# Issue steps of two attention pipelines set anew

## What was changed

Numbers in the tables of steps are altered in both pipelines; no operation is added or taken away. In `group_split`, the moved weight splits are looked up as (group, part) with part 0 or 1; the entry (2, 1) becomes (2, 2). An entry that matches no part has no effect, and the part then goes by `W_SPLIT`, which puts group 2's part 1 at step -13 + 14 = 1. `at` gives group 0 the steps of `AT_START`, group 1 those of `AT_SECOND` where it has one. `STAT` is issued from group 4 on only. The names in `ADD_ON_VECTOR` are head rounds whose rope sum is done by VectorE instead of GpSimd.

```diff
--- before.py
+++ after.py
@@ -239,22 +239,22 @@
     LAG = 2
     PRODUCT = {**{0: -12, 1: -11, 2: -10, 3: -9, 4: -8, 5: -7}, "is": "PRODUCT"}
     COPY = {**{0: -11, 1: -10, 2: -9, 3: -8, 4: -7, 5: -6}, "is": "COPY"}
-    STAT = {**{0: -10, 1: -7, 2: -6, 3: -5}, "is": "STAT"}
+    STAT = {**{0: -10, 1: -8, 2: -6, 3: -5}, "is": "STAT"}
     NORM = {**{0: -8, 1: -5, 2: -4, 3: -3}, "is": "NORM"}
     ROPE = {**{0: -8, 1: -4, 2: -3, 3: -2}, "is": "ROPE"}
     TURN = {**{0: -6, 1: -3, 2: -2, 3: 0}, "is": "TURN"}
     SPLIT = {**{0: -5, 1: -2, 2: -1, 3: 1}, "is": "SPLIT"}
-    AT_START = {"PRODUCT": (-12, -11, -10, -9, -8, -7), "COPY": (-11, -10, -9, -8, -7, -6), "STAT": (-9, -7, -6, -5), "NORM": (-7, -6, -5, -4), "ROPE": (-8, -6, -5, -4), "TURN": (-7, -5, -4, -1), "SPLIT": (-5, -4, -3, 0)}
+    AT_START = {"PRODUCT": (-12, -11, -10, -9, -8, -7), "COPY": (-11, -10, -9, -8, -8, -6), "STAT": (-9, -7, -6, -4), "NORM": (-7, -6, -5, -4), "ROPE": (-8, -6, -5, -4), "TURN": (-7, -5, -4, -1), "SPLIT": (-5, -4, -3, 0)}
     AT_SECOND = {"PRODUCT": {4: -7, 5: -6}, "COPY": {4: -6, 5: -5}}
-    V_SPLIT, V_LOW, W_SPLIT, W_AT_START, W_MOVED = -2, -1, (-15, -13), (-12, -11), {(1, 1): -4, (2, 1): 3}
-    ADD_ON_VECTOR = (0, 2)
+    V_SPLIT, V_LOW, W_SPLIT, W_AT_START, W_MOVED = -2, -1, (-15, -13), (-12, -9), {(1, 1): -4, (2, 2): 3}
+    ADD_ON_VECTOR = (1, 3)
     AT_ONCE, LAST_IN_SCORES = 4, 2
     O_MUL, O_ADD = 11, 12
     LATE_MUL = {46: (4, 0), 47: (4, 1), 49: (5, 0), 50: (5, 1), 53: (6, 0), 54: (6, 1), 60: (7, None)}
     LATE_ADD = {48: 4, 51: 5, 55: 6, 61: 7}
-    X2_STATS, X2_NORMED, X2_TURNED, X2_COPIED = 38, 40, 41, 42
-    MASK_FIRST, NO_PRODUCTS = (1, 6), TILES * (NGR - 1) - 6
-    KEY_GAINS, QUERY_GAINS = (1, 6), 10
+    X2_STATS, X2_NORMED, X2_TURNED, X2_COPIED = 39, 40, 41, 42
+    MASK_FIRST, NO_PRODUCTS = (1, 4, 5, 6), TILES * (NGR - 1) - 6
+    KEY_GAINS, QUERY_GAINS = (1, 6), 11
     LAST_PRODUCT = {0: 1, 1: 3, 2: 4, 3: 5}
     GCOLS = 2 * D + GW
     WPART = (slice(0, 2 * D), slice(2 * D, GCOLS))
@@ -1202,18 +1202,18 @@
     NHALF = 2 * HKV
     COLS = FROWS + HALF
     NPR, LAG = 6, 5
-    UP_AT = (-6, -4, 0, 4, 8, 12, 16, 21)
+    UP_AT = (-6, -4, 1, 4, 8, 11, 16, 20)
     GATE_AT = (-5, -3, 0, 5, 9, 13, 16, 21)
-    DOWN_AT = (-2, 7, 9, 11, 13, 15, 19, 24)
-    TAKE_AT = (3, 7, 9, 11, 13, 16, 20, 25)
+    DOWN_AT = (-2, 6, 10, 11, 13, 15, 18, 24)
+    TAKE_AT = (3, 7, 9, 11, 13, 15, 20, 27)
     GF = 4
     rounds = [("k", 0), ("k", 1)] + [(g, t) for g in range(HKV) for t in range(2)]
-    ROUND_AT = [-8, -7, -6, -4, 3, 6, 10, 14, 18, 21]
-    TURN_AT = [-6, -5, -4, -2, 5, 10, 12, 17, 20, 24]
+    ROUND_AT = [-8, -7, -6, -4, 3, 6, 10, 14, 18, 20]
+    TURN_AT = [-6, -5, -4, -2, 6, 9, 13, 17, 20, 24]
     AHEAD = {1: 0, 2: 1}
     round_at = {s: r for r, s in enumerate(ROUND_AT)}
     turn_at = {s: r for r, s in enumerate(TURN_AT)}
-    VALUES_AT, LOGITS, SHIFT, ROUTE = -4, -6, -5, (-4, -2, -1, 0, 1)
+    VALUES_AT, LOGITS, SHIFT, ROUTE = -4, -6, -5, (-4, -3, -1, 0, 2)
     FIRST = -8
     SECOND_BANK = NHALF - 2
     STORES = (((0, ROWS), (ROWS, SLOTS[0][1])), ((0, SLOTS[1][1]),))
```

## What the kernel has to compute

```python
# layer 0 attention over xn = layernorm(x): x is 1 x 1024 x 256, 16 heads, 4 key heads, D = 128
q, k, v = split(einsum('bsh,oh->bso', x, w_qkv)); q, k = _layernorm(q, qn_g, qn_b), _layernorm(k, kn_g, kn_b)
q = q * cos + _rotate_half(q) * sin            # k likewise
weights = softmax(where(causal, -inf, q @ k.T / sqrt(D)))
s = (weights @ v) @ w_o.T
# layer 0 ffn: a second causal attention with its own rmsnorm, rope and weights, then 8 experts
h = rmsnorm(o @ wo + residual, ff_ln_w); top_vals, top_idx = top_k(h @ gate_w, 2)
out = sum_e we[e] * ((silu(h @ w1[e]) * (h @ w3[e])) @ w2[e]) + residual
x = x + s * silu(out)
# layer 1: attention with a window of 64 keys and 32 front keys, then 8 experts of width 128 with a top-2 router
allowed = ((j <= i) & (j > i - 64)) | ((j < 32) & (j <= i - 64))
s = softmax(q @ k.T / sqrt(128) + mask) @ v @ wo
x = x + s * silu(experts(layernorm(x)))
```

## Baseline

| | before |
|---|---|
| time, median of 3 (lowest, highest) | 562.53 us (560.45, 563.0) |
| the profiled execution's own time; its span | 564.01 us; 562.2 us |
| spans of the 8 cores | 554.9 to 562.2 us |
| granted TensorE clock of the cores | 0.970 to 0.985 |
| busy: PE, DVE, ACT, POOL | 510.9, 397.1, 334.8, 293.5 us |
| PE busy in 100 to 150 us, 200 to 250 us (layer 0 attentions) | 49.97, 49.09 us |
| PE busy in 350 to 440 us (layer 0 experts) | 89.28 us |
| PE busy in 500 to 520 us, 520 to 540 us (layer 1) | 17.88, 18.95 us |

### Its profile

One profiled execution on the slowest core, in us unless ns is written; L12 is line 12 of the kernel. 1 busy time (PEld: TensorE's weight loads), 2 busy tenths in 40 slices (PEclk: granted clock), 3 DMA queues, 4 the chain that ended last, 5 costly groups with the idle time before them and its releaser, 6 DMA issues. The chain is left out here.

```text
span 562.2 us, 10537 instructions; the slowest of 8 cores (554.9 to 562.2 us)
## 1 busy us (share of the span) xinstructions
PE 510.9 (91%) x3500; PEld 451.1 (80%) x3500; DVE 397.1 (71%) x1009; ACT 334.8 (60%) x809; POOL 293.5 (52%) x335
## 2 busy tenths in 40 slices
PE   2877999999999899997999987999999996799996
PEld 2766879889888798886888876999999996476774
DVE  4876687666886676886777452799999895375452
ACT  2675776574885794885775442667766652045453
POOL 1246497163495675765655020677876772224441
PEclk9998999999999999997999998999999999699998
DMA  7561100200301403000001112999878730000000
GB/s 186 139 189 30 38 1 2 94 1 1 94 2 44 164 1 94 2 2 0 2 1 40 35 39 92 285 275 328 260 250 249 232 94 0 1 0 2 1 2 16
DMA packets 24601, 46.25 MB, mean 82 GB/s; under 512 B 3666, under 2 KB 17388, under 8 KB 24548
## 3 DMA queue, kind: packets, MB, share of 16 engines
q1 hardware_dynamic: 24548, 45.58, 26.9%
HBM read 45.35 MB, written 0.22 MB: 81 GB/s over the span
## 5 line engine op out<-in xcount | busy, mean ns | idle before, releaser
L2039 POOL TENSOR_TENSOR e_gl<-e_gf,e_gh 128x212 fp32r<-128x212 f32 x56 | 49.0, 878 | 44.5 <-ACT e_gh L1918 44.3
L795 ACT ACTIVATE l_pr<-l_pr,l_nm 120x964 f32<-120x964 f32 (+4 forms) x56 | 56.1, 1001 | 27.1 <-DVE l_nm L967 26.8
L803 ACT ACTIVATE l_pth<-l_psP 128x480 fp32r<-128x480 f32 (+2 forms) x104 | 50.6, 536 | 34.6 <-PE l_psP L637 34.6
L967 DVE CUSTOM_DVE_ANT_0 l_pr<-l_psS,g_mask 120x964 f32<-120x964 f32 (+3 forms) x48 | 55.2, 1150 | 17.9 <-PE l_psS L67 17.8
L973 DVE TENSOR_TENSOR l_ptl<-l_psP,l_pth 128x480 fp32r<-128x480 f32 (+2 forms) x104 | 59.5, 609 | 7.3 <-ACT l_pth L803 7.2
L65 PE MATMUL l_psO<-l_pth,l_vh 128*128 128x240 f32 (+1 forms) x192 | 57.3, 298 | 2.0 <-DVE l_ptl L973 1.9
L65 PE MATMUL e_psU<-e_xth,e_uhi 128*128 128x212 f32 x200 | 54.8, 274 | 0.1
L1147 POOL TENSOR_SCALAR l_diag<-g_ident,l_rr 120x120 f32<-120x120 f32 x48 | 27.6, 586 | 52.3 <-DVE l_rr L982 52.1
L67 PE MATMUL e_psU<-e_xth,e_ulo 128*128 128x212 f32 x200 | 54.7, 274 | 0.0
L66 PE MATMUL e_psU<-e_xtl,e_uhi 128*128 128x212 f32 x200 | 54.7, 274 | 0.0
L66 PE MATMUL l_psO<-l_ptl,l_vh 128*128 128x240 f32 (+1 forms) x192 | 53.7, 280 | 0.0
(11 more groups left out here) (286 smaller groups left out, 1612.7 us busy)
## 6 DMA issues: line engine op xcount, KB each, us to landing
g_w_raw<-in_w_experts SPq DMA_DIRECT2D x14, 768.0 KB, 5.7
e_w_more<-in_w_experts SPq DMA_DIRECT2D x14, 768.0 KB, 6.0
c_w_raw<-in_w_experts SPq DMA_DIRECT2D x8, 384.0 KB, 7.6
c_raw<-in_w_qkv_c SPq DMA_DIRECT2D x8, 328.0 KB, 5.9
l_wraw<-in_w_qkv_b SPq DMA_DIRECT2D x4, 512.0 KB, 4.4
l_woraw<-in_w_o_b SPq DMA_DIRECT2D x4, 512.0 KB, 5.6
l_wraw<-in_w_qkv_a SPq DMA_DIRECT2D x4, 512.0 KB, 6.6
l_woraw<-in_w_o_a SPq DMA_DIRECT2D x4, 512.0 KB, 4.0
```

Source lines behind the costliest of these rows:

```text
L795: act.activation(x, x, ACT.Exp, scale=-1.0, bias=nm[0:r, c:c + 1], accum_out=rs[0:r, s:s + 1]).then_inc(probs, 1)
L803: act.activation(split_probs(pth, s, b), bank_of(s, b), ACT.Copy).then_inc(pt_hi, 1)
L967: dve.tensor_tensor_reduce(out=pr[0:r, s % NPR, 0:n], in0=psS[0:r, 0:n], in1=m, scale=-1.0, scalar=BIG, op0=ALU.add, op1=ALU.min, accum_ou ...
L2039: pool.tensor_tensor(gl[:, n % G4, :], gf[:, n % G4, :], gh[:, n % G4, :].bitcast(F32), ALU.subtract).then_inc(g_lo, 1)
```

## On the chip

The kernel needs nearly the same time, 0.49% less.

| | before | after |
|---|---|---|
| median of 20 runs each | 562.93 us | 560.01 us |
| ratio of after to before, 95% interval | | 0.9951 [0.9938, 0.9963] |
| the profiled execution's own time; its span | 564.01; 562.2 us | 562.36; 560.6 us |
| spans of the 8 cores | 554.9 to 562.2 us | 552.4 to 560.6 us |
| busy: PE, DVE, ACT, POOL | 510.9, 397.1, 334.8, 293.5 us | 509.2, 403.8, 332.8, 288.6 us |

The kernel is faster by 0.49%, about 2.8 us.

What follows compares the result with a forecast made beforehand. The prediction took TensorE to bound layer 0's attentions and layer 1's end to be reached through TensorE. It summed 562.5 less 1.9 and less about 0.3 to 560.3 us, and predicted 560.5 us, between 556.5 and 564.5.

Steps and rivals of the forecast that it cites:

- layer 1 would carry the sum: Layer 1's attention: 1.9 us of the forecast gain, beside about 0.3 us for everything else.
- Stops of TensorE at the head turns of layer 1: Layer 1's attention: three stops for GpSimd's unfinished addition, 1.9 us in all, should go with a step more after the product.
- The round of 20 to 24: Layer 1's last head round, turn at step 24: named among the rounds whose extra step should remove a stop.
- Router, up, down and take steps: Layer 1: down products and takes only move work within a full engine; no gain was counted.
- TensorE's longest wait for a mask of layer 1: Layer 1, before a score: the mask's 0.9 us may shift, not go.
- The mask first at tiles 4 and "front": Layer 0's attentions: mask first at the front tile and tile 4 gives the masks 0.5 us at most.
- The split of group 2's weights: Layer 0, split moved from step 3 to step 1: a loss of 0.5 us, as much regained at step 3.
- the way to a slower kernel: VectorE held at step 1, tile 2's mask over 2 us late, a layer 1 down product waiting: 566 us; slower 0.19.
- TensorE is full in that stretch: Layer 0, around step 1 of the moved weight split: stated beside the allowed loss of 0.5 us.
- The later second split: Kernel start, two steps later: frees VectorE for x and may delay a product, nothing net.
- the moved additions of the start: Rope additions moved between GpSimd and VectorE: two rounds win what two others lose, nothing net.
- layer 0 was to give 0.3 us: The forecast's about 0.3 us beyond layer 1's 1.9 us; masks were given 0.5 us at most.

## Review

### Why the prediction was right, and where it was wrong

**The outcome.** The forecast was 560.5 us from 562.5 us; measured were 560.0 us, a ratio of 0.9951. The main cause is layer 1: with its tables alone the kernel took 0.9918 of the time before, interval 0.9888 to 0.9948, and layer 1 came down from a median of 83.6 us to 79.3 us, just as in the full change (79.4 us). There TensorE's idle time fell from 11.9 to 9.4 us (core 0, before and full change). With layer 0's tables alone the time was unchanged, 1.0013 with an interval from 0.9977 to 1.0048. That layer 1 would carry the sum was right.

**Stops of TensorE at the head turns of layer 1, 1.9 us: right in size, and in cause for two of three stops.** The prediction said that the three turns at which TensorE stops get a step more behind their product, so that GpSimd's 1.27 us addition is done in time. All three stops vanished, and with these steps changed alone layer 1 took 80.7 us instead of 82.4 us on core 0, 1.7 us less, the whole kernel 0.9944. But only two of the stops, 1.0 us together, stood at such turns. The third, 0.8 us, stood at the turn in step 20 of a round whose steps (18 and 20) are not altered; it went because the last round's q product of 1.9 us now stands in step 20 ahead of that turn and fills the wait. The round of 20 to 24 that was named for it had no stop. That the sum held was luck in this part.

**Router, up, down and take steps, nothing: the term was missed.** "Down products and takes move work within a full engine" left out that VectorE stands idle there at times and that the first mask waits for it. These entries are worth at most 1.5 us (82.4 less 79.2 us is 3.2 us for the whole of layer 1, less the 1.7 us), and 0.8 us by TensorE's idle time. What is read of it: the search for the two best experts moved one step up into 1.02 us in which VectorE had idled for ScalarE's tanh, and the first mask came 20.8 us after layer 1's start instead of 21.8 us. TensorE's longest wait for a mask of layer 1, which was to shift and not go, shrank from 0.9 to 0.6 us, and the one of 0.9 us itself to 0.4 us. Which of the up, down and take steps count was not isolated.

**The mask first at tiles 4 and "front", 0.5 us at most: mis-sized.** It gives 3.5 us between steps 37 and 43. The sum of mask waits had been judged by its longest entry (3.8 us at tile 1) and by the small regular ones (0.4 us at tile 3). A third kind was passed over: 2.2 us, once, at step 40, where the mask of tile 4 stood in VectorE's program order behind a rope that was held 3.28 us by GpSimd. The busy times pointed to it: the prediction had TensorE busy for 47 to 50 us of each 50, but in 250 to 300 us it was 45.4 us, at a clock of 0.93. With only that order changed the largest wait there but GpSimd's was 0.60 us, and TensorE's granted clock, 0.66 to 0.86 on all eight cores in 255 to 265 us, was 1.00 on all. So a wait of 2.2 us was worth more than itself: idle time fell by 1.3 us and the stretch by 3.5 us. The other 2.2 us were slower matmuls, for in the kernel before, cores with the same idle time took 35.5 to 35.7 us at a mean clock of 0.95 and 36.5 to 37.0 us at 0.91.

**The split of group 2's weights a loss of 0.5 us, regained: wrong.** The mechanism was named (VectorE stands for ScalarE's half of the split, ahead of tile 2's mask), even as the way to a slower kernel, but in the sum it was cancelled. "TensorE is full in that stretch" was no shelter, since there is one pair of banks for scores and the next scores can't begin before the mask. With this one entry changed the mask of tile 2 came 1.9 us later, and 0.45 us of this came back. The later second split and the moved additions of the start, both "nothing net", may cost as well: the first mask came at 43.4 us instead of 42.0 us, and no other entries than those of the start are left for it.

**So the sum was nearer than its terms, and that was luck.** Two misses of opposite sign met: layer 1 was to give 1.9 us and gave 4.3 us, layer 0 was to give 0.3 us and took 1.5 us more (means of cores). In layer 0, 1.4, 1.7 and 2.2 us were lost before step 37 and 4.1 us won behind it. For the 2.2 us lost between steps 7 and 37 (158.8 to 161.0 us) up to 0.9 us comes from the mask put first; the rest was not isolated. Single cores differ there by 3 us and more, in good part by one wait of TensorE for ScalarE near step 29, of 0.3 to 2.2 us before and up to 3.2 us after.

**What stays open.** Layer 1 gave 3.2 us on cores whose clock stayed full to the end (82.3 to 82.7 us before, 79.0 to 79.6 us after) but 4.3 us in the median, because before four of eight cores had a lowered clock near their end and took 84.6 to 85.8 us, and after only one (81.2 us). Over the four profiles with layer 1's tables as before it was 15 cores of 32, over the three with all of its new tables 6 of 24. This leans to the new tables, but no run here isolates what lowers the clock there.

### What to carry to other kernels

An instruction that frees a shared buffer for the busiest engine belongs ahead of anything in the same queue that may wait for a third engine: a rope or a weight split of 1.4 us ahead of a mask holds the buffer for what it waits for as well, here 3.3 or 3.4 us, and not only for what it takes. Give a result that passes through three engines one step more than its busy time seems to need, or put independent work of the waiting engine ahead of it, as the q product that hid 0.8 us here; and fill an engine's known idle times with side work such as a router's search. When a wait is to go by a change, look up at which step it stands and what changes ahead of that step. When a list of waits is summed, locate every large one, the unique ones too; and price a wait of some microseconds on TensorE with the clock that may go down with it.

By the Trainium skill (PSUM — Partial Sum Buffer, Engine vs sequencer instructions), the queues of ScalarE, VectorE and GpSimd are strictly first in, first out. The trace agrees: the mask that was ready stood 3.28 us behind the held rope.

### What the runs showed of the hardware

The granted clock after a stall was the surprise. Two waits of 1.40 and 2.21 us within 5 us (core 3) were followed by a lowered clock, through a stretch in which TensorE was never idle (0.60 in 260 to 265 us); all eight cores had it lowered in 255 to 265 us. With only the mask put ahead of the rope, and so with waits of 1.43 and 0.60 us in about the same place, the clock stayed at 1.00. And in layer 1 the same program on the same chip had the lowered clock near its end on some cores and not on others: two cores before, in 530 to 552 us (the stretch, its length, busy time and count of PE, its weight loads, DVE, ACT and POOL, then the granted clock, DMA share and GB/s; core 0, then core 1):

```profile
530.00:545.00 15.00, 13.04 (x83) 9.77 (x81) 6.87 (x35) 9.08 (x37) 8.31 (x13) 1.00 0.01 2
545.00:552.00 7.00, 4.99 (x26) 3.58 (x25) 2.44 (x6) 2.26 (x8) 0.00 (x0) 1.00 0.07 18
```

```profile
530.00:545.00 15.00, 13.76 (x80) 9.94 (x79) 8.09 (x36) 8.16 (x34) 6.74 (x10) 1.00 0.00 1
545.00:552.00 7.00, 6.14 (x39) 4.85 (x40) 2.83 (x14) 5.19 (x21) 2.17 (x4) 0.86 0.01 4
```

Their layer 1 took 82.4 and 84.6 us.
